# Per-token head attention: 32x32 block transposes on VectorE and a compact softmax in the scores pass

## The edit

Scores pass: VectorE transposes each rotated 128x1024 tile in 32x32 blocks, reading and writing strided. ScalarE puts the four 32-partition quadrants of the result, two halves each, into a layout with 64 features on partitions, in eight copies of 32x512 for q and for k. TensorE keeps only the four score items, behind slots 7, 8, 10 and 11. VectorE multiplies the scores by a mask of ones and zeros, adds up the foreign columns to 16 columns for each row, and does the softmax on 128x256, with one exponential for the tile; it spreads the weights over 32-column blocks, transposes them, and SyncE stores 128x512 for each tile. Values pass: the load is 128x512, and VectorE expands it by two multiplications to the 128x2048 that TensorE reads.

```diff
-            self.attn = dram("attention_weights", (NT, P, HEADS * P))
+            self.attn = dram("attention_weights", (NT, P, HEADS * Q))
...
                 def tile(t, first=False, last=False):
...
-                        if not first:
-                            item(t.n - 1, s, isinstance(t.n, int) and t.n == 1)
+                        if not first and s in SLOTS:
+                            scores(t.n - 1, SLOTS[s], isinstance(t.n, int) and t.n == 1)
...
+                SLOTS = {7: 0, 8: 1, 10: 2, 11: 3}
+
+                def scores(n, g, first=False):
+
+                        if g == 0:
+                            pe.wait_ge(paired_done, n * 2 * COPIES + 2 * COPIES)
+                        if not (first and g < 2):
+                            pe.wait_ge(masked, n * 4 + (g - 1))
                         for q in range(4):
+                            rows = slice(g // 2 * HD, (g // 2 + 1) * HD)
+                            at = slice(q * P, (q + 1) * P)
+                            mm = nc.tensor.matmul(ps_b[g % 2][:, at], paired[0][rows, g % 2, at],
+                                                  paired[1][rows, g % 2, at], start=True, stop=True)
                         mm.then_inc(sc_done, 1)
...
+                def exp(n):
+                    act.wait_ge(shifted, n + 1)
+                    nc.scalar.activation(compact[:], compact[:], ACT.Exp, scale=HD ** -0.5).then_inc(exp_done, 1)
+
+                def pair(n, m):
+
+                    act.wait_ge(features_done, n * 2 + (m + 1))
+                    if not (isinstance(n, int) and n == 0):
+                        act.wait_ge(sc_done, n * 4)
+                    for a in range(4):
+                        for half in range(2):
+                            to = a // 2 * 2 + half
+                            nc.scalar.copy(paired[m][to * Q:(to + 1) * Q, a % 2, :],
+                                           by_feature[a * Q:(a + 1) * Q, half, :]).then_inc(paired_done, 1)
 
                 x_parts(0, 0)
                 x_parts(1, 1)
+                pair(0, 0)
 
                 def tile(t):
-                    back(t.n - 1, lambda: x_parts(t.n + 1, 1 - t.par))
+                    pair(t.n - 1, 1)
+                    x_parts(t.n + 1, 1 - t.par)
+                    exp(t.n - 1)
+                    pair(t.n, 0)
...
+                def features(n, m, turn):
+
+                    dve.wait_ge(turn, n + 1)
+                    if not (isinstance(n, int) and n == 0 and m == 0):
+                        dve.wait_ge(paired_done, n * 2 * COPIES + m * COPIES)
+                    dst = by_feature[:]
+                    nc.vector.transpose(dst.rearrange("p two (s h) -> p h two s", h=HEADS),
+                                        qk[m][:].rearrange("p (h two f) -> p h two f", h=HEADS, two=2)
+                                        ).then_inc(features_done, 1)
+
+                def take(n, g):
+
                     dve.wait_ge(sc_done, n * 4 + (g + 1))
+                    if not (isinstance(n, int) and n == 0 and g == 0):
+                        dve.wait_ge(reduced, n * 4 + g)
+                    nc.vector.tensor_tensor(own[:].rearrange("p (q c) -> p q c", q=4),
+                                            ps_b[g % 2][:].rearrange("p (q c) -> p q c", q=4),
+                                            mask[:].unsqueeze(1).to_broadcast([P, 4, P]), ALU.mult).then_inc(masked, 1)
                     dve.wait_ge(masked, n * 4 + (g + 1))
+                    if g == 0 and not (isinstance(n, int) and n == 0):
+                        dve.wait_ge(soft, n * 5)
+                    nc.vector.tensor_reduce(compact[:, g * 4:g * 4 + 4, :],
+                                            own[:].rearrange("p (q t h) -> p q h t", q=4, h=HEADS), AX.X,
+                                            ALU.add).then_inc(reduced, 1)
+
+                def to_peak(n):
+                    dve.wait_ge(reduced, n * 4 + 4)
+                    nc.vector.tensor_reduce(peak[:], compact[:], AX.X, ALU.max).then_inc(soft, 1)
+                    dve.wait_ge(soft, n * 5 + 1)
+                    nc.vector.tensor_tensor(compact[:], compact[:], peak[:].unsqueeze(2).to_broadcast([P, HEADS, HEADS]),
+                                            ALU.subtract).then_inc(shifted, 1)
+
+                def weights(n):
+                    dve.wait_ge(exp_done, n + 1)
+                    nc.vector.tensor_reduce(total[:], compact[:], AX.X, ALU.add).then_inc(soft, 1)
+                    dve.wait_ge(soft, n * 5 + 2)
+                    nc.vector.reciprocal(total[:], total[:]).then_inc(soft, 1)
+                    dve.wait_ge(soft, n * 5 + 3)
+                    nc.vector.tensor_tensor(compact[:], compact[:], total[:].unsqueeze(2).to_broadcast([P, HEADS, HEADS]),
+                                            ALU.mult).then_inc(soft, 1)
+                    dve.wait_ge(soft, n * 5 + 4)
+                    if not (isinstance(n, int) and n == 0):
+                        dve.wait_ge(prob_done, n)
+                    nc.vector.tensor_tensor(spread[:], compact[:].unsqueeze(2).to_broadcast([P, HEADS, 2, HEADS]),
+                                            two[:].unsqueeze(1).to_broadcast([P, HEADS, 2, HEADS]), ALU.mult
+                                            ).then_inc(soft, 1)
+                    dve.wait_ge(soft, n * 5 + 5)
+                    if not (isinstance(n, int) and n == 0):
+                        dve.wait_ge(pt_stored, n * 16)
+                    nc.vector.transpose(prob_t[:], spread[:].rearrange("p g t h -> p (g t h)")).then_inc(prob_done, 1)
 
                 def tile(t, first=False, last=False):
+                    n = t.n - 1
+                    if not first:
+                        rotate(n, 1, k_done, k_turn, isinstance(n, int) and n == 0)
+                        features(n, 1, k_turn)
                     if not last:
                         normalize(At(t.n + 1, t.half + t.par, 1 - t.par))
+                    if not first:
+                        take(n, 0)
+                        take(n, 1)
+                    if not last:
+                        x_parts(t.n + 1, 1 - t.par)
+                    if not first:
+                        take(n, 2)
+                        take(n, 3)
+                        to_peak(n)
                     rotate(t.n, 0, q_done, q_turn, first)
+                    features(t.n, 0, q_turn)
+                    if not first:
+                        weights(n)
+
...
-                        self.hold(sp, a_done, n * 2)
+                        self.hold(sp, p_done, n * 2)
                         sp.wait_ge(x2_stored, n * 16)
-                    sp.dma_start(prob_t[:].rearrange("p g t h -> p (g t h)"), row(self.attn, n)).then_inc(p_in, 16)
+                    sp.dma_start(blocks[:].rearrange("p g c -> p (g c)"), row(self.attn, n)).then_inc(p_in, 16)
...
-                            pe.wait_ge(p_in, n * 16 + 16)
+                            pe.wait_ge(p_done, n * 2 + 1)
+                        if s == 7:
+                            pe.wait_ge(p_done, n * 2 + 2)
...
+                def expand(n):
+                    dve.wait_ge(p_in, n * 16 + 16)
+                    if not (isinstance(n, int) and n == 0):
+                        dve.wait_ge(a_done, n * 2)
+                    for b in range(2):
+                        at = slice(b * 8, b * 8 + 8)
+                        nc.vector.tensor_tensor(prob_t[:, at, :, :].rearrange("p g (a t) h -> p g a (t h)", a=4),
+                                                blocks[:, at, :].unsqueeze(2).to_broadcast([P, 8, 4, Q]),
+                                                quad[:].unsqueeze(1).to_broadcast([P, 8, 4, Q]), ALU.mult
+                                                ).then_inc(p_done, 1)
+
                 def residual(n):
                     dve.wait_ge(r_in, n * 16 + 16)
                     dve.wait_ge(o_done, n + 1)
@@ -1694,11 +1721,13 @@
                     norm_2.vector(dve, n, res[:], res_n[:])
 
                 def tile(t):
+                    expand(t.n - 1)
                     normalize(t.n + 1)
                     back(t.n - 1)
                     x_parts(t.n + 1, 1 - t.par)
                     residual(t.n - 1)
```

More of the change, by code:

```diff
@@ L52 @@
 PI_IN = 3.1415925
-NEVER = -3.0e38
 class At:
@@ L1130, in scores_pass @@
             turned = sb("turned", [P, BANK])
[L1131 to L1136, removed]
+            by_feature = sb("by_feature", [P, 2, BANK])
+            paired = [sb(f"{m}_paired", [P, 2, BANK]) for m in "qk"]
+            own = sb("own", [P, BANK])
+            two = sb("two", [P, 2, HEADS])
+            compact = sb("compact", [P, HEADS, HEADS])
+            peak = sb("peak", [P, HEADS])
             total = sb("total", [P, HEADS])
+            spread = sb("spread", [P, HEADS, 2, HEADS])
+            prob_t = sb("prob_t", [P, HEADS * Q])
             ps_x = self.ps(ctx, "s_ps_x", [P, DB, P])
@@ L1140, in scores_pass @@
```

(115 more changed lines are left out.)

## The computation

```python
q = (x @ wq.T).reshape(b, s, H, HD)          # b*s = 4096 tokens, H = 16, HD = 64
k = (x @ wk.T).reshape(b, s, H, HD)
v = (x @ wv.T).reshape(b, s, H, HD)
q = apply_rope(q, inv_freq)
k = apply_rope(k, inv_freq)
scores = einsum('bshd,bstd->bsht', q, k) / sqrt(HD)   # 16 x 16 for each token
weights = softmax(scores, axis=-1)
attn = einsum('bsht,bstd->bshd', weights, v)
return attn.reshape(b, s, HIDDEN) @ wo.T
# around it: x + 0.5*moe(norm(x)), x + attn(norm(x)), x + 0.5*moe(norm(x))
```

## The kernel as it stood

| what | value |
|---|---|
| time, median of three runs | 7090.95 us (7087.19 to 7096.11) |
| the profiled execution: its own time, its span | 7095.32 us, 7093.6 us |
| busy over the span: PE, DVE, ACT, POOL | 95%, 60%, 33%, 24% |
| 3300 to 3500 us (scores pass): PE, DVE, ACT busy of 200 us; granted clock | 200.00, 132.89, 107.43; 1.00 |
| 3688 to 3692 us (behind the last tile's projection): PE busy of 4 us; granted clock | 4.00; 0.50 |
| 3900 to 4100 us (values pass): PE, DVE, ACT busy of 200 us; granted clock | 195.55, 77.46, 54.91; 1.00 |
| ScalarE, copy of 128x512 from PSUM (L1278) | 581 ns |
| load of one tile's weights in the values pass, 1024 KB | 5.7 us to landing |

### One profiled run, no edit

How to read it: one execution, slowest core, us unless ns; L and a number is a source line. 1 busy time by engine, 2 the same in 40 slices (tenths; PEclk the granted TensorE clock), 3 DMA queues, 4 the chain that set the end, 5 groups by cost and what they waited for, 6 DMA issues and landing times. The chain is left out here.

```text
span 7093.6 us, 118134 instructions
## 1 busy us (share of the span) xinstructions
PE 6740.7 (95%) x32880; PEld 5395.7 (76%) x32881; DVE 4252.1 (60%) x5790; ACT 2327.4 (33%) x3591; POOL 1733.7 (24%) x2033
## 2 busy tenths in 40 slices
PE   5799999999999969999988999979999999999998
PEld 2578888878888858887876777757888888888886
DVE  8676666666676746666654433435655655665654
ACT  5232323222232225555552222222322222232322
POOL 0333333333333300000000000003434333343343
PEclk9899999999999979999999999989999999999999
DMA  8888897888988821111112222256666666667664
GB/s 288 191 176 174 168 193 156 179 173 169 193 176 184 177 80 46 49 47 44 50 64 98 106 103 106 106 136 177 178 172 181 168 173 171 176 176 182 179 179 127
DMA packets 589817, 1041.86 MB, mean 147 GB/s; under 512 B 42161, under 2 KB 444081, under 8 KB 577200
## 3 DMA queue, kind: packets, MB, share of 16 engines
q1 hardware_dynamic: 462464, 663.56, 38.2%
q0 software_dynamic: 108864, 344.03, 18.7%
q10 hardware_dynamic: 18432, 33.56, 1.3%
HBM read 756.83 MB, written 306.71 MB: 150 GB/s over the span
## 5 line engine op out<-in xcount | busy, mean ns | idle before, releaser
L744 POOL DMA_INDIRECT m_xg<-normalized_rows,m_x_at x1080 | 1107.2, 1025 | 474.5 <-issue 227.8
L76 PE MATMUL m_ps_g<-m_w_hi,m_x_hi 128*128 128x512 f32 x2112 | 861.3, 408 | 84.8 <-DVE m_x_lo L981 80.4
L76 PE MATMUL m_ps_o<-m_w_hi,m_m_hi 128*128 128x512 f32 x2112 | 841.9, 399 | 16.9 <-DVE m_m_lo L1018 11.5
L78 PE MATMUL m_ps_o<-m_w_hi,m_m_lo 128*128 128x512 f32 x2112 | 841.2, 398 | 0.0
L77 PE MATMUL m_ps_o<-m_w_lo,m_m_hi 128*128 128x512 f32 x2112 | 840.4, 398 | 0.0
L77 PE MATMUL m_ps_g<-m_w_lo,m_x_hi 128*128 128x512 f32 x2112 | 839.6, 398 | 0.0
L78 PE MATMUL m_ps_g<-m_w_hi,m_x_lo 128*128 128x512 f32 x2112 | 838.7, 397 | 0.0
L78 PE MATMUL m_ps_u<-m_w_hi,m_x_lo 128*128 128x512 f32 x2112 | 837.8, 397 | 0.0
L76 PE MATMUL m_ps_u<-m_w_hi,m_x_hi 128*128 128x512 f32 x2112 | 837.5, 397 | 0.0
L77 PE MATMUL m_ps_u<-m_w_lo,m_x_hi 128*128 128x512 f32 x2112 | 837.0, 396 | 0.0
L887 ACT CAST m_w_hi<-m_turned_gate_down 128x1024 fp32r<-128x1024 f32 x512 | 500.0, 1047 | 810.6 <-PE m_ps_o L78 702.8
(11 more groups left out here) (267 smaller groups left out, 12259.3 us busy)
## 6 DMA issues: line engine op xcount, KB each, us to landing
m_nat_gate_down<-n_L_ffn_gate_weight_dram SPq DMA_DIRECT2D x264, 512.0 KB
m_nat_up<-in_L_ffn_up_weight_dram SPq DMA_DIRECT2D x264, 512.0 KB, 13.7
m_nat_gate_down<-n_L_ffn_down_weight_dram SPq DMA_DIRECT2D x128, 512.0 KB, 15.2
turned_down_weights<-m_turned_gate_down SPq DMA_DIRECT2D x32, 2048.0 KB, 17.4
m_turned_gate_down<-turned_down_weights SPq DMA_DIRECT2D x32, 2048.0 KB, 8.7
attention_weights<-s_prob_t ACTq DMA_DIRECT2D x128, 256.0 KB, 2.1
v_prob_t<-attention_weights SPq DMA_DIRECT2D x32, 1024.0 KB, 5.7
m_xg<-normalized_rows,m_x_at POOLq DMA_INDIRECT x1080
```

Of the source, the lines that this page charges most:

```text
L76: nc.tensor.matmul(out, x_hi, w_hi, start=start, stop=False)
L78: return nc.tensor.matmul(out, x_lo, w_hi, start=False, stop=stop)
L744: nc.gpsimd.indirect_dma_start(xg[:, t.par, b * 256:(b + 1) * 256], None, self.xn.rearrange("n (a h) -> (n a) h", a=4), bass.IndirectOffse ...
```

## A guess before measuring

The prediction took TensorE as the scores pass's bound before, and a loop of 31.5 us per tile through VectorE, ScalarE and TensorE after. Sum: 7091 - 65 (scores) + 4 (drain) - 20 (values) = 7010 us, range 6955 to 7070.

## Timing with the edit

New time over old: 1.0115, so slower.

The changed kernel takes 7175.28 us (median of four runs, 7171.99 to 7177.86) against 7093.53 us before (7087.19 to 7100.41, four runs): ratio 1.0115, 95% interval 1.0099 to 1.0131. It is slower by 82 us, where 81 us less was forecast. The profiled execution took 7177.86 us, its span is 7176.1 us. Of the experiments' runs one, at 12849.98 us with a granted clock of 0.514, is left out of its ratio.

The account below looks back on a forecast made before the run.

Parts of the forecast that it names:

- which loop would take its place: Scores pass: VectorE's order closes a loop through ScalarE and TensorE, 31.5 us per tile; TensorE waits about 3 us.
- forecast gain of 2.1 us per tile: Scores pass: 31.5 us per tile instead of 33.6, over 31 tiles 65 us gained.
- transpose k: Scores pass, VectorE: transposing the rotated k, 128x1024, put at 1.2 us per tile.
- ScalarE's eight copies: Scores pass: eight 512-column copies after the transpose of k, 4.3 us, estimated from the 581 ns of one.
- first score item to the end of the last: Scores pass, TensorE: the score items with four slots and the turn of x between them, 11.5 us.
- last mask and reduction: Scores pass, VectorE: the last take of scores after the last score item, 1.5 us.
- peak and shift: Scores pass, VectorE: softmax step between the last take and rotating q, 0.9 us.
- divide, spread, transpose: Scores pass, VectorE: last operations of the loop, after the transpose of q, 2.5 us.
- handovers: Scores pass: passing work between engines around the loop, 0.2 us per tile in all.
- strongest way to slower: Scores pass: clock falls in each tile's wait, tile 40 us, kernel near 7270 us; chance of slower by over 0.2%: 0.12.
- smaller load: Values pass: weights' load shrinks to a quarter, VectorE's expansion adds 2 x 1.2 us; 20 us gained.
- The drain behind the last tile: End of the scores pass, after its last tile: costs some 4 us more.

## Afterwards

### Why the prediction was wrong

**Main cause.** The change took about 5.4 us of TensorE's transposing per tile away, but tied rotation of k, its transpose, ScalarE's copies, the score items, masking, rotation of q, its transpose and the division into one loop that no part of the next tile can overtake. It takes 36.8 us per tile against 33.6 before, and this stretch lost 86 us, more than the 82 us of the whole. Shown by order alone: with q rotated and transposed ahead of the masking, the same operations took 6966.04 us, 216 us less than the changed kernel and 134 less than the kernel before. (Beside the experiments' runs the kernel before took 7100.48 us, which puts the changed kernel at 7182; differences in this part are taken from these.)

**Right: that TensorE would cease to be the bound, and which loop would take its place.** The prediction laid out the loop step by step and let TensorE wait about 3 us per tile, mostly ahead of the first score item. The trace has that wait, 149.1 us in 31 times (4.4 us in the mean without the last), and a second of 1.0 us for the rotated q. With 1.5 us of small operations of the normalization taken away, which lie off the loop, the kernel took 7183 us, unchanged; with the two transposes writing contiguously, 1.4 us less on the loop, it took 7117 us.

**Wrong: the size of the loop, put at 31.5 us per tile.** It is 36.8 us in the mean, so the forecast gain of 2.1 us per tile became a loss of 3.2. One tile, from 3299.8 to 3337.1 us of the trace, took 37.3 us and shows the terms:

| term of the sum | predicted | traced tile |
|---|---|---|
| rotate k | 4.1 | 4.2 |
| transpose k | 1.2 | 2.1 |
| ScalarE's eight copies | 4.3 | 5.2 |
| first score item to the end of the last | 11.5 | 14.6 |
| last mask and reduction | 1.5 | 1.8 |
| peak and shift | 0.9 | 0.8 |
| rotate q | 4.1 | 4.2 |
| transpose q | 1.2 | 1.8 |
| divide, spread, transpose | 2.5 | 2.6 |
| handovers | 0.2 | in the rows above |

**The clock, the largest miss (2.6 us per tile).** The prediction took TensorE at full clock inside the loop and kept the half clock for its strongest way to slower, at 40 us per tile and 7270 us. It happened, in a weaker form: the clock fell to 0.50 behind these waits of 4.0 to 4.7 us (in the traced tile it was 0.58, 0.50, 0.79 and 1.00 in four stretches of 3 us), so the score items took 14.07 us in the mean instead of 11.44. With the wait filled by matmuls that nobody needs, the clock stayed at 1.00 and the kernel took 7116 us, 66 us less. So the waits cost twice, once as waits and once behind them. The Trainium skill ("TensorE: Matmul & The Clock Gate", "Loop structure matters more than you think") says: "Whether your matmuls stay warm is determined by **your loop nest**"; the trace agrees, and here it was a wait on other engines, not on a load, that the loop nest placed between the matmuls.

**The price of the strided transpose (1.4 us per tile).** It was read off a transpose of the expert layers that writes its elements next to each other, 1.21 us. This one reads in order but writes with a step of 64 bytes and takes 1.97 us; writing contiguously, which leaves the features in an order that the scores can't use, it took 1.25. The reduction over the tokens' columns, which reads with a step of 64 bytes, takes 1.03 us where the contiguous maximum before took 0.69; it is another operation, so the step is not shown to be the whole reason. The kernel before held the warning: ScalarE's copy of 64x512 that writes with a step of 64 bytes took 1.04 us, its contiguous 128x512 copy 0.58. Here are these two in the kernel before and the transpose in the changed one (count, then ns at least, median, at most):

```profile
L1261 ACT COPY s_k_t<-s_ps_b x128: 1005/1036/1062, 2647.0 to 3686.2; 64x512 f32<-64x512 f32 x128
L1278 ACT COPY s_prob_t<-s_ps_b x128: 561/587/589, 2665.9 to 3701.5; 128x512 f32<-128x512 f32 x128
```

```profile
L1318 DVE STREAM_TRANSPOSE s_by_feature<-s_k_rows x32: 1893/1965/1973, 2644.5 to 3782.1; 128x1024 f32<-128x1024 f32 x32
```

The Trainium skill ("SBUF — State Buffer", "Door 1: The DMA port swizzle") says that SBUF has lines of 16 bytes, that "each access that crosses to a new line pays a penalty", and that fp32 can be strided for free up to four elements. The transpose and the copy, with a step of 16 elements, agree; no run here shows a smaller step.

**ScalarE's copies (0.9 us).** The prediction put eight copies at 4.3 us, estimated from one copy of 581 ns, though eight times 581 ns are already 4.65. They take 5.09 us, a copy of 32x512 0.62. A quarter of the partitions saved nothing against the 128x512 copy at 0.58.

**The values pass and the drain.** 20 us were forecast from the smaller load and the waits it ends, 16.6 were gained; in the traces of the four experiments, whose values pass is the same, 9 to 13. The drain behind the last tile was to cost 4 us; the stretch from the last q matmul to the values pass grew by 11.4, from 54.7 to 66.1 us. TensorE waits 16.3 us there for the last tile's paired k, and the loop has a part in it: the stretch is 60.7 us with contiguous writes and 53.4 with q rotated and transposed early.

The balance on the steady scores pass: forecast 2.1 us less per tile, found 3.2 us more. The difference of 5.3 us is about the clock (2.6), the two transposes (1.5), the copies (0.9) and the last reduction (0.3). Neither of the two largest terms would alone have turned the sign of the whole: with the clock kept, or with the transposes writing contiguously, the kernel still took 7116 or 7117 us, 0.2% more than before.

### What to carry to other kernels

When work leaves a full engine, add up the loop that the remaining handovers close, and compare it with the engine's own sum; if the loop comes within some per cent of the old tile time, the sign of the result hangs on every term in it. Put work that is ready early (here the next q) into the waits of the loop and not behind its last handover. Price each operation by a row with the same access step and the same neighbours, and price TensorE behind a wait at the clock that the trace shows after such waits.

### What the runs showed of the hardware

- Twenty unneeded 512-column matmuls per tile made the changed kernel 66 us faster; the granted clock stayed at 1.00 through the wait, and the score items behind it took 11.44 us instead of 14.07.
- With the transposes writing contiguously, waits of 2.6 to 3.3 us, one per tile, still left the granted clock of their stretch at 0.94, and the score items behind them took 13.0 us or more in nearly every tile instead of 11.4. With q rotated and transposed early, waits of 0.2 to 1.6 us left it at 0.99; five tiles still took 13.0 us.
- A 128x1024 transpose on VectorE takes 1.25 us writing contiguously and 1.97 us with a step of 64 bytes.
